# A two-layer graph network on 8 cores: first bias read late and transposed on chip, last group in two sides, new orders

## What was changed

The first bias is read as a row, with the late weights, broadcast to all partitions; TensorE transposes it ("b1t") and VectorE copies it ("b1b"), where GpSimd had multiplied ones by it. The last own group is done in two sides of 256 columns; side 1 of each half of the features goes to a bank of its own, two of the four results are computed ahead of its last part, and VectorE adds the sides to the copies. The orders of all engines, the order of the loads (75 tile loads instead of 77) and their slots are new; below are the first and last steps of the lists.

```diff
-RESULT_BANKS = (4, 5, 2, 6)
+RESULT_BANKS = (2, 6, 7, 3)
+SIDE_BANKS = (4, 5)
...
 PE_ORDER = """
-turn 0, hidden 0, turn 1, hidden 1, turn 2, hidden 2, turn 3, hidden 3, turn 4, hidden 4, deg 0, turn 5
-hidden 5, col 0 0, erow 1 0, turn 6, erow 3 0, erow 7 0, erow 4 0, erow 6 0, hidden 6, deg 1, erow 2 0
-col 0 1, col 1 1, turn 7, erow 5 0, erow 2 1, hidden 7, erow 3 1, deg 2, erow 6 1, erow 5 1, erow 3 2, col 0 2
...
+turn 0, hidden 0, turn 1, hidden 1, deg 0, turn 2, col 0 0, erow 1 0, erow 3 0, hidden 2, turn 3, erow 4 0
+hidden 3, turn 4, erow 7 0, hidden 4, deg 1, erow 6 0, col 1 1, erow 2 0, turn 5, col 0 1, erow 5 0, erow 2 1
+hidden 5, turn 6, erow 3 1, erow 6 1, hidden 6, deg 2, erow 5 1, erow 3 2, col 1 2, col 0 2, erow 5 2, col 2 2
+turn 7, erow 7 1, erow 4 1, hidden 7, erow 6 2, deg 3, erow 4 2, b1t, col 0 3, col 3 3, col 2 3, row 4 3
+col 1 3, deg 4, bprep, row 5 3, col 1 4, col 3 4, row 5 4, col 0 4, deg 5, row 6 4, row 6 3, row 6 5, col 0 5
...
-late 2, proj 0, turn0 2, late 3, proj 2, turn0 3, late 4, proj 3, turn0 4, late 6, proj 4, turn0 6, late 1
-own 0, proj 6, turn0 1, late 5, proj 1, late 7, turn0 5, own 2, proj 5, own 3, turn0 7, own 4, proj 7, own 6
-own 1, own 5, own 7
+turn0 2, proj 0, turn0 3, late 4, proj 2, late 6, late 1, proj 3, turn0 4, own 0, turn0 6, proj 4, turn0 1
+late 5, proj 6, own 2, proj 1, turn0 5, late 7, own 3, turn0 7, proj 5, own 4, proj 7, own 6, own 1, own 5
+own 7
 """
...
 DVE_ORDER = """
-sum 0 7, mean 0, mean 1, mean 2, sum 0 4, sum 0 1, sum 0 5, sum 0 0, mean 3, sum 0 3, mean 4, sum 0 2, mean 5
-sum 0 6, fold 0, degA 0, d0 0, sum 1 1, mean 6, scaleU 0, add 0 0, d1 0, sum 1 5, sum 1 6, sum 1 3, sum 1 4
+sum 0 1, sum 0 4, mean 0, sum 0 6, sum 0 7, mean 1, mean 2, sum 0 5, sum 0 2, sum 0 0, sum 0 3, fold 0, sum 1 7
+degA 0, d0 0, scaleU 0, mean 3, add 0 0, sum 1 4, mean 4, sum 1 1, sum 1 5, d1 0, sum 1 6, sum 1 2, sum 1 3
...
 ACT_ORDER = """
-relu0 0, turned0 0, sq 0, relu0 1, ucopy 0, turned0 1, sq 1, ucopy 1, relu0 2, turned0 2, sq 2, relu0 3
-ucopy 2, turned0 3, relu0 4, ucopy 3, turned0 4, sq 3, ucopy 4, relu0 5, turned0 5, ucopy 5, relu0 6, sq 4
+relu0 0, turned0 0, sq 0, relu0 1, ucopy 0, relu0 2, turned0 1, sq 1, sq 2, ucopy 1, relu0 3, turned0 2
+ecopy 1 0, sq 3, ucopy 2, ecopy 3 0, relu0 4, turned0 3, ucopy 3, ecopy 4 0, turned0 4, ecopy 7 0, ecopy 6 0
...
 LOAD_ORDER = """
-x 0, weights, t 0 7 17, x 1, t 0 4 16, t 0 3 15, x 2, t 0 6 14, t 0 1 13, x 3, t 0 5 12, t 0 0 11, t 0 2 10
-x 4, t 3 0 9, t 1 6 8, x 5, t 7 0 7, t 1 3 6, t 1 1 5, t 6 0 4, x 6, t 1 0 3, t 1 5 2, t 1 4 1, t 4 0 0
-t 1 2 17, t 1 7 11, x 7, t 2 2 3, t 2 0 9, t 2 6 7, t 2 3 0, t 5 0 11, t 2 7 4, t 2 1 9, t 2 4 13, t 3 1 5
-t 2 5 4, t 6 1 11, t 5 1 9, t 3 2 13, t 3 3 4, t 5 2 5, t 3 4 11, t 3 7 9, t 3 5 13, t 7 1 10, t 3 6 17
+x 0, t 0 4 12, t 0 7 7, t 0 1 3, x 1, t 0 6 4, t 0 2 8, x 2, weights, t 0 5 9, t 0 0 10, x 3, t 7 0 16, t 0 3 11
+x 4, t 1 7 6, t 1 4 5, t 3 0 17, t 1 0 2, t 1 2 1, t 1 1 0, t 4 0 4, t 1 5 13, t 1 6 14, t 6 0 7, t 1 3 6, x 6
+t 2 2 10, t 2 0 16, x 5, t 2 5 15, t 5 0 2, t 2 4 4, t 2 1 7, t 2 6 16, t 2 7 0, t 3 1 3, t 6 1 4, t 2 3 2
+t 5 1 0, t 3 2 3, t 3 3 7, x 7, t 3 6 4, t 5 2 0, t 4 1 3, t 7 1 1, t 3 7 8, t 3 5 0, t 6 2 10, t 3 4 8, t 4 2 1
...
-    b1 = nc.dram_tensor("b1", [HID, 1], F32, kind="ExternalInput").ap()
+    b1 = nc.dram_tensor("b1", [1, HID], F32, kind="ExternalInput").ap()
...
                 if kind == "weights":
                     sp.dma_start(W1s[:, :, :], W1t).then_inc(weights_in, 16)
-                    sp.dma_start(b1s[:, :], b1).then_inc(weights_in, 16)
                 if kind == "more":
                     sp.dma_start(W2s[:, :], W2t).then_inc(weights_late, 16)
+                    sp.dma_start(b1s[:, :], b1.to_broadcast([P, HID])).then_inc(weights_late, 16)
...
-                if kind == "b1b":
-                    pool.wait_ge(weights_in, 32)
-                    nc.gpsimd.tensor_scalar(b1b[:, :], b1b[:, :], b1s[:, 0:1], None, ALU.mult).then_inc(b1b_ok, 1)
...
+                if kind == "b1b":
+                    dve.wait_ge(b1t_ps, 1)
+                    nc.vector.tensor_copy(b1b[:, :], ps[:, PROJ_BANKS[0], DF:DF + HID]).then_inc(b1b_ok, 1)
...
-            dve.wait_ge(unit_ps, units)
+
+            def add_side(f):
+                dve.wait_ge(last_own, 3 + f)
+                nc.vector.tensor_tensor(turned[:, f, DF:GN], turned[:, f, DF:GN], ps[:, SIDE_BANKS[f], 0:DF], ALU.add
+                                        ).then_inc(own_ok_dve, 1)
+
+            def scale_result(b):
+                dve.wait_ge(res_ps, b + 1)
+                nc.vector.scalar_tensor_tensor(out=hY[:, 1, b], in0=ps[:, RESULT_BANKS[b], 0:DF],
+                                               scalar=d1[:, OWN, b:b + 1], in1=bl1s[:, :],
+                                               op0=ALU.mult, op1=ALU.add).then_inc(scaled_ok, 1)
+
+            def finish_result(b):
+                dve.wait_ge(scaled_ok, b + 1)
+                nc.vector.scalar_tensor_tensor(out=hY[:, 1, b], in0=hY[:, 1, b], scalar=0.0, in1=final_x[:, b],
+                                               op0=ALU.max, op1=ALU.add).then_inc(res_ok, 1)
+
             dve.wait_ge(proj_ps, 2 * GROUPS)
-            nc.vector.tensor_copy(turned[:, 1], ps[:, 1, :]).then_inc(own_ok_dve, 1)
-            for b in range(QB):
-                dve.wait_ge(res_ps, b + 1)
-                then(nc.vector.scalar_tensor_tensor(out=hY[:, 1, b], in0=ps[:, RESULT_BANKS[b], 0:DF],
-                                                    scalar=d1[:, OWN, b:b + 1], in1=bl1s[:, :],
-                                                    op0=ALU.mult, op1=ALU.add))
-                nc.vector.scalar_tensor_tensor(out=hY[:, 1, b], in0=hY[:, 1, b], scalar=0.0,
-                                               in1=xs[:, END_OF[OWN] % X_RING, b],
-                                               op0=ALU.max, op1=ALU.add).then_inc(res_ok, 1)
+            dve.wait_ge(last_own, 2)
+            nc.vector.tensor_copy(turned[:, 1, :], ps[:, 1, :]).then_inc(own_ok_dve, 1)
+            dve.wait_ge(own_ok, 1)
+            dve.wait_ge(own_ok_dve, 1)
+            add_side(0)
+            scale_result(0)
+            finish_result(0)
+            scale_result(1)
+            finish_result(1)
+            add_side(1)
+            scale_result(2)
+            finish_result(2)
+            scale_result(3)
+            finish_result(3)
...
-            act.wait_ge(unit_ps, units)
             act.wait_ge(proj_ps, 2 * GROUPS)
-            nc.scalar.activation(turned[:, 0], ps[:, 0, :], ACT.Copy).then_inc(own_ok, 1)
+            act.wait_ge(last_own, 1)
+            nc.scalar.activation(turned[:, 0, :], ps[:, 0, :], ACT.Copy).then_inc(own_ok, 1)
...
+            def result(b, f):
+                return nc.tensor.matmul(ps[:, RESULT_BANKS[b], 0:DF], turned[:, f, b * P:(b + 1) * P], Wl1s[:, f],
+                                        start=f == 0, stop=f == KF - 1)
...
+                if kind == "b1t":
+                    pe.wait_ge(weights_late, 80)
+                    pe.wait_ge(turn_ok, 2 * GROUPS)
+                    nc.tensor.transpose(ps[:, PROJ_BANKS[0], DF:DF + HID], b1s[:, :], ident[:, :]).then_inc(b1t_ps, 1)
...
-                if kind == "own":
+                if kind == "own" and g == OWN:
+                    i = END_OF[g]
+                    pe.wait_ge(Ylo_ok, i + 1)
+                    pe.wait_ge(late_read, 2 * GROUPS)
+                    for half in range(2):
+                        wait_low(pe, g, half)
+                    for side in range(2):
+                        for f in range(KF):
+                            into = ps[:, SIDE_BANKS[f], 0:DF] if side else ps[:, f, 0:DF]
+                            at = slice(side * DF, (side + 1) * DF)
+                            if (side, f) == (1, 1):
+                                pe.wait_ge(own_ok, 1)
+                                pe.wait_ge(own_ok_dve, 1)
+                                pe.wait_ge(x1_ok, 2 * GROUPS)
+                                for b in range(2):
+                                    result(b, 0)
+                                    result(b, 1).then_inc(res_ps, 1)
+                            for nb in range(QB):
+                                high = hi[:, high_of(g, nb // 2)[0], nb % 2, at]
+                                low_half = half_tile(last_stay(OWN, g)[0], nb // 2)[1][:, nb % 2, at]
+                                Yhi = Yparts[:, i % Y_RING, 0, nb, f * P:(f + 1) * P]
+                                Ylo = Yparts[:, i % Y_RING, 1, nb, f * P:(f + 1) * P]
+                                nc.tensor.matmul(into, Yhi, high, start=side == 1 and nb == 0, stop=False)
+                                nc.tensor.matmul(into, Ylo, high, start=False, stop=False)
+                                last = nc.tensor.matmul(into, Yhi, low_half, start=False, stop=nb == QB - 1)
+                            last.then_inc(last_own, 1)
```

(114 more changed lines are left out.)

4 lines of the change are left out of this document (1 added, 3 removed).

## The computation

```python
# N = 4096, DF = 256, HID = 128
h = maximum(layernorm(x), 0)
h = (h @ W1.T + b1) @ W2.T + b2
A = adj + eye(N); s = A.sum(1) ** -0.5
x = x + (s[:, None] * A * s[None, :]) @ h
h = maximum(layernorm(x), 0)
d = where(adj.sum(1) > 0, adj.sum(1) ** -0.5, 0)
out = x + relu(((d[:, None] * adj * d[None, :]) @ h) @ W + b)
```

## Where the time went without the edit

| | |
|---|---|
| time, median of 3 runs | 390.05 us |
| span of the profiled execution, slowest core | 384.4 us |
| spans of the 8 cores | 380.3 to 384.4 us |
| TensorE (PE) busy | 345.5 us, 90% |
| VectorE (DVE) busy | 205.4 us, 53% |
| ScalarE (ACT) busy | 107.2 us, 28% |
| GpSimd (POOL) busy | 92.2 us, 24% |
| 16 DMA engines busy | 70.0% |
| chain that ended last | PE 85%, DMA 5%, ACT 3%, DVE 3% |

### Its profile

One profiled execution on the slowest core, in us unless ns is written; L12 is line 12 of the kernel. 1 busy time (PEld: TensorE's weight loads), 2 busy tenths in 40 slices (PEclk: granted clock), 3 DMA queues, 4 the chain that ended last, 5 costly groups with the idle time before them and its releaser, 6 DMA issues.

```text
span 384.4 us, 7383 instructions; the slowest of 8 cores (380.3 to 384.4 us)
## 1 busy us (share of the span) xinstructions
PE 345.5 (90%) x2610; PEld 330.5 (86%) x2610; DVE 205.4 (53%) x385; ACT 107.2 (28%) x232; POOL 92.2 (24%) x98
## 2 busy tenths in 40 slices
PE   0176887999998999999999999999899999999994
PEld 0165777999998999999999999999799998988883
DVE  0456744694674486457463542202454687878624
ACT  0375643331530000000000000014004486785820
POOL 1031003102202200301203021000925564866410
PEclk9999999999998999999999999999999999999999
DMA  6999999999999999999999984336475051140001
GB/s 179 330 335 335 343 335 344 337 338 335 319 328 345 332 304 328 315 286 303 341 333 344 364 248 140 128 111 203 181 238 202 13 208 55 58 165 2 0 0 58
DMA packets 14869, 90.93 MB, mean 237 GB/s; under 512 B 1776, under 2 KB 2800, under 8 KB 4976
## 3 DMA queue, kind: packets, MB, share of 16 engines
q1 hardware_dynamic: 14832, 90.45, 70.0%
HBM read 89.92 MB, written 0.52 MB: 235 GB/s over the span
## 4 chain that ended last, share of the span: by engine, by line
PE 85%; DMA 5%; ACT 3%; DVE 3%; issue 3%; SPq 0%; DVEq 0%; ACTq 0%
PE ps L735 58%; PE ps L772 6%; PE ps L873 4%; PE ps L871 4%; PE ps L872 4%; PE ps L855 4%; PE ps L726 3%; DMA more_tiles<-adj 3%; DMA tiles<-adj 2%; PE ps L812 1%; ACT hY L641 1%; ACT turned L654 1%; PE ps L842 1%; DVE rsum L499 1%; DVE rsum L498 1%
## 5 line engine op out<-in xcount | busy, mean ns | idle before, releaser
L735 PE MATMUL ps<-U,tiles 128*128 128x129 f32 (+1 forms) x1696 | 198.2, 277 | 2.5 <-DVE acc L569 1.8
L735 PEld LDWEIGHTS ps<-U,tiles 128*128 128x128 f32 x1696 | 194.9, 193 | 3.3 <-issue 3.0
L679 ACT ACTIVATE hi<-tiles 128x1024 fp32r<-128x1024 f32 x16 | 16.6, 1051 | 153.2 <-PE ps L735 143.2
L569 DVE TENSOR_TENSOR acc<-acc,ps 128x258 f32<-128x258 f32 x56 | 23.2, 422 | 64.6 <-PE ps L735 64.5
L418 POOL TENSOR_TENSOR power<-degree,half_neg 128x4 f32<-128x4 f32 x8 | 8.1, 1008 | 152.6 <-DVE degree L519 152.6
L735 PE MATMUL ps<-U,more_tiles 128*128 128x129 f32 (+1 forms) x352 | 41.1, 275 | 0.0
L735 PEld LDWEIGHTS ps<-U,more_tiles 128*128 128x128 f32 x352 | 40.2, 191 | 0.2
L726 PE MATMUL ps<-ident,hY 128*128 128x128 f32 x64 | 13.7, 386 | 24.7 <-ACT hY L641 21.8
L726 PEld LDWEIGHTS ps<-ident,hY 128*128 128x128 f32 x64 | 11.2, 203 | 25.8 <-issue 25.8
L772 PE MATMUL ps<-W1s,turned 128*128 128x128 f32 x128 | 26.4, 391 | 5.3 <-ACT turned L654 5.3
L772 PEld LDWEIGHTS ps<-W1s,turned 128*128 128x128 f32 x128 | 24.7, 296 | 7.6 <-issue 7.6
(11 more groups left out here) (70 smaller groups left out, 337.1 us busy)
## 6 DMA issues: line engine op xcount, KB each, us to landing
tiles<-adj SPq DMA_DIRECT2D x64, 1024.0 KB, 9.6
more_tiles<-adj SPq DMA_DIRECT2D x13, 1024.0 KB, 9.8
xs<-x SPq DMA_DIRECT2D x16, 512.0 KB, 7.5
out<-hY SPq DMA_DIRECT2D x4, 128.0 KB, 1.7
Wl1s<-Wl SPq DMA_DIRECT2D x1, 256.0 KB, 6.4
W1s<-W1t SPq DMA_DIRECT2D x1, 128.0 KB, 3.3
W2s<-W2t SPq DMA_DIRECT2D x1, 128.0 KB, 6.2
b2s<-b SPq DMA_DIRECT2D x1, 128.0 KB, 6.2
```

Source lines behind the costliest of these rows:

```text
L569: nc.vector.tensor_tensor(acc[:, at, 0:COL_ONE], acc[:, at, 0:COL_ONE], ps[:, 4 + half, 0:2 * UW].rearrange("p (b n) -> p b n", b=2)[:, :, ...
L679: nc.scalar.activation(hi[:, place], half_tile(stay[0], half)[0], ACT.Copy).then_inc(hi_ok, 1)
L735: last = nc.tensor.matmul(ps[:, bank, b * UW + cols.start:b * UW + cols.stop], tile[:, j, at:at + P], operand(j), start=opens and b == 0 a ...
```

## Timing with the edit

Change in run time: +1.1%.

The change made the kernel slower: 394.32 us (median of 4 runs, 392.17 to 395.36) against 390.0 us (389.56 to 390.48) for the kernel before beside it, a ratio of 1.0106 with a 95% interval of 1.0071 to 1.0140. Measured again later, the same kernel took 392.9 us against 386.51 us, a ratio of 1.0146 (1.0114 to 1.0178).

What follows compares the result with a forecast made beforehand. The prediction took TensorE, busy 90% of the span, to bound the kernel. From 390.05 us it took 2.7 us for the start, net of moved work and waits, and 1.0 us for the tail: about 386.4 us, range 382 to 392.5 us.

Steps and rivals of the forecast that it cites:

- The start: First adjacency product, after the fold and degree of group 0: near 51 us, 14 us earlier than 65.51 us.
- The moved work: Groups 2 to 5 turned and projected behind the first product: some 2.7 us a group, about 10 us moved.
- The tail: After the last accumulation: two results run ahead, about 1.2 us saved, less perhaps 0.3 us for 256-column matmuls; net 1 us.
- the bias costs nothing: First bias, moved from GpSimd to one transpose: no effect on the time.
- The waits: TensorE at the earlier start: 1 to 3 us of waits, for tile (1, 0), and some slow matmuls.
- The sum: Whole kernel: 390.05 us less 2.7 us net at the start and 1.0 us at the tail, about 386.4 us.
- The other side: Products outrun tiles; TensorE idles away the start's gain and carries the moved 10 us: about 394 us; slower given 0.18.

## Afterwards

### Why the prediction was wrong

The forecast was 386.4 us, 3.6 us faster; measured were 394.32 us, 4.3 us slower. The main cause of the loss is the supply of tiles: with each reload into a used slot halved, the kernel after took 382.8 us and the kernel before, halved in the same way, 383.5 us, so that the whole loss of 1.1 to 1.5% went away. Why no gain was left either is the moved work, which ate up the earlier start.

- **The start.** Forecast: the first adjacency product at 51 us instead of 65.5 us, since degree 0 no longer stands behind four more groups and the sum no longer behind x of group 5. Measured: 52.1 us, the fold of group 0 at 45.9 us. Right within 1 us on the slowest core; on the mean of the 8 cores the product came 11.7 us earlier, at 52.4 us instead of 64.1 us.
- **The moved work.** Forecast: groups 2 to 5 are turned and multiplied behind the start, some 10 us. Measured: sixteen such matmuls took 1.95 us each time instead of 3.75 us, four times, and three transposes 1.1 us each, 11.0 us in all. Right in size.
- **The tail.** Forecast: 1 us gained. The trace shows 1.3 us (7.1 us behind the last accumulation instead of 8.7, less 0.3 us for narrower matmuls). The new code with all old orders measured 0.17% faster than before, 0.65 us, with an interval that takes in zero. About right in the trace, and hardly measurable in the time. That the bias costs nothing isn't settled by itself: with the old orders it hid, with the new ones TensorE waited 2.0 us for its load.
- **The waits: the step that failed.** It said: "The start also brings 1 to 3 us of waits, for tile (1, 0), and some slow matmuls." Measured were 7.4 us more waiting and 3.5 us more of slow products, 10.9 us in all. Behind the first product TensorE waited 12.4 us instead of 5.0 us (7.5 us of it for folds, a tile and the bias, 2.8 us where a "turn" now follows its "hidden" at once and waits for ScalarE's copy), and some products behind a wait ran slower, 5.47 us for one that takes 3.75. The waits were not at the start either: they came with the folds of groups 1, 2 and 3 at 82.6, 122.5 and 161.1 us and with the bias at 169.2 us. The transfers ran at their limit (share 0.94 to 1.00 until 200 us) before and after the change, and the first sum of a row, the last sum of a row and the products all hang on the next tile. An earlier product doesn't bring a tile earlier. The mean start of degree 4, the fifth of the degree steps on TensorE, was 184.5 us after the change, and 176.2 us with halved reloads: 8.3 us lost to supply, where the kernel before lost some 4.
- **The sum.** Its terms give less than it took: 14.5 us of start, less four groups of 2.7 us, less 1 to 3 us of waits leave 0.7 to 2.7 us, and it took the upper end. With halved reloads in both kernels the start was 12.7 us earlier and was followed by 12.0 us more work and 0.7 us more waiting. So even with the tiles at hand hardly anything of the forecast 3.7 us came: with halved reloads the kernel after was 0.3% faster than the kernel before, within the intervals.
- **Why it was not seen.** The sum took every microsecond of an earlier start, less the moved work, as one at the end. That holds for a TensorE that is never short of tiles, and the trace before did suggest it: TensorE had no idle time from 66 to 100 and from 150 to 200 us. But the DMA engines were full in the same stretches (share 1.00 and 0.96). Two resources were both near their limit, and moving one earlier left the other. The halved reloads show how near: they took 0.7% off the kernel before as well (386.8 to 383.5 us).
- **The other side.** The prediction's own counter-case was this one: earlier products outrun the tiles, about 394 us. Its mechanism is what was seen, in part: TensorE waited 7.4 us more, not the 13.4 us that the start had gained, and the slow products added 3.5 us. That its number came within 0.5 us is luck: its own terms, all of the start idled away, 10 us of moved work and 1 us gained at the end, make about 399 us. "Slower" had been given a chance of only 0.18, though the row of DMA shares was there to raise it.
- **What was ruled out.** The split of the last group and the late bias as code are not the loss: with all old orders the new code took 385.76 us against 386.81 us for the kernel before. The place of the late weights is not the main part: moved behind the first tiles of row 7 they gave a ratio of 1.0127 to the kernel before against 1.0146, 0.7 us, within the intervals.
- **What was not ruled out.** Some share of the moved work in the loss itself. With the turn and the product of group 2 put ahead of degree 0, into idle time, the ratio was 1.0116, between the two measurements of the kernel after (1.0106 and 1.0146), and a gain of 1 to 2 us would be hidden in the intervals.
- **What stays open.** Which part of the new tile order makes the tiles late. The trace shows two things, neither tried alone: the first "turn" and so the first squares come 7 us later, which holds the load of x of group 3 until 30.07 us (22.73 us before); and fewer bytes have come by 200 us (61 MB against 64 MB). Of this shortfall some 2 MB belong to the late weights: between 160 and 170 us the transfers moved 171 and 57 GB/s, which by itself takes 43 GB/s off the mean of the 50 us from 150 us on, and that mean is 280 GB/s instead of 319. Waiting for free slots doesn't tell the kernels apart there, since the queue waited 42.9 us for slots in those 50 us before the change and 44.5 us after it.

The Trainium skill says in "TensorE: Matmul & The Clock Gate", under "What's actually happening", that the engine's default is a throttled clock of 1.2 GHz, released to 2.4 GHz by activity and taken back after idling. The trace agrees with it: 3.75 us for sixteen matmuls early, between waits, and 1.95 us for the same sixteen behind the first product, and on a core of the kernel before a granted clock of 0.62 before that product and of 0.99 behind it. This is why the moved work cost only half of what it had taken. It also fits the waits that cost more than their length: behind 1.73 us of waiting, with granted clocks of 0.90 and 0.75, a product took 5.47 us instead of 3.75 us. Not every wait did so: behind 2.01 us of waiting 96 matmuls took 10.96 us, where they take 10.90 us elsewhere.

### What to carry to other kernels

Where two resources are both full, pulling the work of one forward gained nothing here: count for each milestone how many tiles it needs and how many the transfers can have brought by then. Halving the bytes of the loads, with everything else left alone, is a quick test of which one holds, and it also shows what the change is worth when the other resource is out of the way: here 12.7 us of earlier start against 12.0 us more work behind it. And a load put into a full queue can cost what waits behind it in every in-order list, not its own bytes: 0.7 MB cost 8.7 us where a sum stood behind it.
